# A table moved from gathering to look-up in the first turn of a DLRM tower, and the end of its last turn rebuilt

## The chip, the cores and the metric

The kernel runs on one core of a Trainium2 chip. The metric is the device time of one execution in microseconds (us); lower is better. The kernel before takes 351.15 us, the median of 3 runs (351.14 to 351.32). Its profiled execution took 350.92 us, with a span of 349.1 us between the first and the last instruction.

## The reference, cut to what matters

For each of 2048 samples there is a dense vector of 128 numbers and 26 table rows of 128 numbers, each picked by an id. The 27 vectors' pairwise dot products (351 pairs) and the dense vector go through three layers.

```python
e = jnp.stack([tbl_0[ids[:, 0]], ..., tbl_25[ids[:, 25]]], axis=1)      # (2048, 26, 128)
combined = jnp.concatenate([dense[:, None, :], e], axis=1)              # (2048, 27, 128)
inter = jnp.einsum('bfd,bgd->bfg', combined, combined)[:, iu0, iu1]     # the 351 pairs f < g
h = jnp.concatenate([dense, inter, dense], axis=1)                      # (2048, 607)
h = jnp.maximum(h @ W_top1 + b_top1, 0)                                 # 512
h = jnp.maximum(h @ W_top2 + b_top2, 0)                                 # 256
y = h @ W_top3                                                          # (2048, 1)
```

Fifteen of the tables have 1000 rows (table 24 is one of them), the others 1250, 12500 or 125000. All is float32.

## The kernel before, in words

**Turns.** The batch is cut into TURNS = 8 turns of 256 samples, each with two halves b = 0, 1 of 128 samples. Turn 0 is written out, turns 1 to 7 are a loop on TensorE (L452); on VectorE and ScalarE turn 1 and turn 7 are written out and 2 to 6 are a loop. All order is by hand: each engine has its own program, joined by semaphores.

**Two ways to fetch a row.** Sixteen tables are gathered: for each half and each table GpSimd issues one indirect DMA (L304), 32 a turn and 256 in all, in the order of GATHER_TABLES, into `rows`. They go in packs of PACK = 4 tables (k = 0 to 3); a pack's semaphore is `gathered[b][k]`. TensorE turns the rows of a pack by four transposes (L352) and ScalarE, or VectorE for the odd packs of b = 1, copies the pack from PSUM to `vecT` (L721, L542). The other ten tables (LOOKUP_TABLES, 1000 rows each) lie in SBUF and are looked up: ScalarE copies ids to a PSUM bank (L682), VectorE compares them with row numbers into a one-hot matrix (L534, three buffers), TensorE multiplies it with the table's 8 blocks, as a high and a low part (L336, L337), and ScalarE copies the result to `vecT` (L708).

**Splits.** High and low parts are made in turn 0: per table a copy to the high part (`high_item`, L690), one of the raw table to a bank (`raw_to_bank`, L700) and a subtraction by VectorE (`low_table`, L559). The first four look-ups of turn 0 use the raw float32 table instead (L333).

**Pairs.** `gram` (L364 to L378) multiplies each sample pair's 27 vectors with each other: 64 small matmuls for each of two bank pairs r = 0 (`psT`) and r = 1 (`psG`). ScalarE (q = 0, 1; L729) and VectorE (q = 2, 3; L512) move them as four copies of 27 x 432 to `gsb`. In turn 0, for r = 1, ScalarE moves q = 2, 3 too (L735). Nine DMAs of a triple of columns each (`spread_triple`, L215) lay them out as `terms`: triple t gives HEIGHT[t] partitions.

**Layers.** `high_terms` (L749) and `low_terms` (L586) split the terms; layers 1 to 3 (L392 to L420) of turn t - 1 run on TensorE inside turn t.

**The order of TensorE in a turn** (L453 to L468): look-ups 0 to 6, transposes of packs 0, 1 of b = 0, look-up 7, packs 2, 3, look-ups 8, 9, layer 1's first chunk, gram(b = 0), three chunks of layer 1, packs of b = 1 with layer 2 between (pack 3 of b = 1 ahead of layer 2's last 18 matmuls), gram(b = 1), layer 3.

**The end** (from L470): after gram(7, 1) its copies; then the 9 spreads of b = 1 are issued by SyncE (3), ScalarE (2) and GpSimd (4); meanwhile TensorE multiplies the dense part (12 matmuls, L480 to L482) and 28 matmuls whose result nobody reads (L488). When the spreads have landed, ScalarE makes the high part of the last pairs (L758), TensorE does layers 1 to 3 (L494 on), and the result is stored.

Of the kernel before, what the change touches and what calls it, by code (L numbers as in the profile page):

```python
# [4 lines left out]
P = 128  # L5
D = 128
# [13 lines left out]
FIRST_IDS = [(0, 1), (1, 4), (4, LOOKUPS)]  # L20
# [3 lines left out]
GATHER_TABLES = [t for t in range(TABLES) if t not in LOOKUP_TABLES]  # L24
# [5 lines left out]
PACKS = -(-GATHERS // PACK)  # L30

# [10 lines left out]
HEIGHT = [2, 5, 8, 11, 14, 17, 20, 24, 26]  # L42
TRIPLES = len(HEIGHT)
OFFSET = [sum(HEIGHT[:t]) for t in range(TRIPLES)]

BIAS_ROW = sum(HEIGHT)
assert BIAS_ROW < P
# [6 lines left out]
WARM = 28  # L54
# [11 lines left out]
def build(nc, dense_t, gather_ids, lookup_ids, gather_tables, lookup_tables, w_terms, w2, b2, w3, out):  # L66
# [4 lines left out]
    with ExitStack() as ctx:  # L71
# [15 lines left out]
        h1_low = sbuf("h1_low", [P, CHUNKS1, SPAN], f32r)  # L87
        terms_high = sbuf("terms_high", [P, 2, TERMS, P], f32r)
# [4 lines left out]
        with ExitStack() as early:  # L93
            first_ids = sbuf("first_ids", [P, LOOKUPS, SPAN], i32, stack=early)
# [24 lines left out]
        psT = psum("psT", [P, 2, 512])  # L119
        psG = psum("psG", [P, 2, 512])  # L120
        psM = psum("psM", [P, 2, 512])

        idx_in = [sem(f"idx_in{n}") for n in range(2)]
        first_ids_in = [sem(f"first_ids_in{n}") for n in range(len(FIRST_IDS))]
        first_ids_spread = sem("first_ids_spread")
        ids_in = [sem(f"ids_in{n}") for n in range(2)]
        dense_in = sem("dense_in")
# [35 lines left out]
        SPREAD = 16 * TRIPLES  # L163


        ACT_TRIPLES, POOL_TRIPLES, SP_TRIPLES = [6, 4], [0, 1, 2, 3], [5, 8, 7]
# [10 lines left out]
        def pack_moved(turn, b, k):  # L177
# [5 lines left out]
            return scalar_packs, turn * sum(each) + b * each[0] + S_PACKS[b].index(k) + 1  # L183

# [27 lines left out]
        def spread_triple(queue, b, t, done=None):  # L212

            flat = "p j s -> p (j s)"
            queue.dma_start(terms[OFFSET[t]:OFFSET[t] + HEIGHT[t], b, 0:COLS, :].rearrange(flat),  # L215
                            gsb[ROWS * b:ROWS * b + HEIGHT[t], COLS * t:COLS * (t + 1), :].rearrange(flat))\
                 .then_inc(spread_in[b] if done is None else done, 16)

        @block.sync
        def _(sp):  # L220
# [11 lines left out]
            def spread(turn, b, triples=range(TRIPLES)):  # L232
# [5 lines left out]
                for t in triples:  # L238
                    spread_triple(sp, b, t)
# [5 lines left out]
            for n in (5, 2, 6, 3, 7, 8, 9):  # L245
                load_table(sp, n)
            load_dense(0)
# [6 lines left out]
            sp.dma_start(b2s[:, :], b2).then_inc(constants_in, 16)  # L254
            load_ids(1, 1)
            load_ids(1, 0)
# [692 lines left out]
```

## Time and profile before

| | us |
|---|---|
| median of 3 runs | 351.15 |
| profiled execution | 350.92 |
| its span | 349.1 |
| busy TensorE (matmuls) | 333.3 (95%) |
| busy GpSimd | 245.8 (70%) |
| busy VectorE | 264.2 (76%) |
| busy ScalarE | 196.5 (56%) |

The busy times are those of one profiled execution. Issuing of DMAs by SyncE and ScalarE is not counted as busy. A matmul's duration overlaps the next one's: in a stream of 128x256 matmuls each takes some 283 ns and a new one starts every 0.12 us. The chain that ended last runs 37% of the span through GpSimd's gathers and 41% through TensorE.

### The profile page before, as it was taken

To read this page: it belongs to the slowest core of one execution; us is meant where nothing else is said; L and a number is where in the kernel's file an instruction comes from. 1 tells how busy PE (TensorE), PEld (TensorE's weight loads), DVE (VectorE), ACT (ScalarE), POOL (GpSimd) and SP (SyncE) were. 2 spreads that over 40 slices of the span, in tenths; PEclk is the share of its full clock that TensorE was granted. 3 is DMA by queue.
4 is the path that set the end of the run, shared out by engine and by line. 5 is a ranking of instruction groups with operands and counts; after the bars stand their busy time and mean duration, and the time that the engine had idled before them with its cause. 6 is when DMAs were issued, how large, how long until landed. Compare 5 with 4: busy or idle time off the path is not lost.

```text
span 349.1 us, 10547 instructions
## 1 busy us (share of the span) xinstructions
PE 333.3 (95%) x4338; PEld 322.9 (92%) x4338; DVE 264.2 (76%) x221; ACT 196.5 (56%) x358; POOL 245.8 (70%) x267
## 2 busy tenths in 40 slices
PE   7998779999999999999999999999999999999986
PEld 7797779999999999999999999999899999999986
DVE  7999769996697867976698767968689666964421
ACT  4689968765347444565447544574537544473522
POOL 6777777777777777777777777777777777777020
PEclk9999989999999999999999999999999999999999
DMA  7996324352334333352333423342332523222100
GB/s 289 389 371 210 90 61 110 99 160 61 103 102 129 84 79 96 88 158 57 101 105 81 129 71 95 98 146 62 105 82 80 152 59 100 72 68 55 37 23 2
DMA packets 22509, 38.89 MB, mean 111 GB/s; under 512 B 6892, under 2 KB 11740, under 8 KB 22492
## 3 DMA queue, kind: packets, MB, share of 16 engines
q1 hardware_dynamic: 13762, 21.26, 19.2%
q0 software_dynamic: 8320, 16.83, 18.7%
q10 hardware_dynamic: 410, 0.59, 0.5%
q8 instruction: 9, 0.15, 0.2%
q14 instruction: 8, 0.07, 0.1%
HBM read 35.52 MB, written 0.01 MB: 102 GB/s over the span
## 4 chain that ended last, share of the span: by engine, by line
PE 41%; POOL 37%; issue 13%; DMA 4%; DVE 3%; ACT 1%; DVEq 0%; ACTq 0%; POOLq 0%
POOL rows L304 37%; PE psT L336 9%; PE psT L337 8%; PE psT L374 4%; PE psT L333 4%; PE psG L374 3%; DMA rows<-tbl,idx 3%; DVE onehot L534 2%; PE psM L392 2%; PE psM L397 2%; PE psM L393 2%; PE psT L352 1%; PE psG L352 1%; PE psM L408 1%; PE psM L410 1%
## 5 line engine op out<-in xcount | busy, mean ns | idle before, releaser
L304 POOL DMA_INDIRECT rows<-tbl,idx x256 | 242.9, 949 | 79.4 <-issue 75.9
L534 DVE TENSOR_TENSOR onehot<-psI,row_number 128x2048 fp32r<-128x2048 f32 x79 | 177.3, 2281 | 24.8 <-ACT psI L682 13.3
L336 PE MATMUL psT<-onehot,table_high 128*128 128x256 f32 x608 | 149.3, 287 | 2.6 <-issue 1.9
L337 PE MATMUL psT<-onehot,table_low 128*128 128x256 f32 x608 | 146.8, 283 | 0.0
L336 PEld LDWEIGHTS psT<-onehot,table_high 128*128 128x128 f32 x608 | 116.2, 191 | 4.6 <-issue 3.7
L337 PEld LDWEIGHTS psT<-onehot,table_low 128*128 128x128 f32 x608 | 116.4, 191 | 0.0
L708 ACT ACTIVATE vecT<-psT 128x256 f32<-128x256 f32 x80 | 51.0, 637 | 58.2 <-PE psT L337 51.0
L374 PE MATMUL psT<-vecT 128*59 128x54 f32 x1024 | 32.4, 224 | 2.6 <-ACT vecT L708 1.4
L374 PEld LDWEIGHTS psT<-vecT 128*59 128x59 f32 x1024 | 30.4, 139 | 4.8 <-issue 1.6
L374 PE MATMUL psG<-vecT 128*59 128x54 f32 x1024 | 30.5, 218 | 0.0
L729 ACT ACTIVATE gsb<-psT 27x432 f32<-27x432 f32 x32 | 16.7, 522 | 23.1 <-PE psT L374 19.8
L374 PEld LDWEIGHTS psG<-vecT 128*59 128x59 f32 x1024 | 29.1, 134 | 0.0
L392 PE MATMUL psM<-terms_high,w_high 128*128 128x256 f32 x112 | 28.6, 288 | 0.0
L393 PE MATMUL psM<-terms_high,w_low 128*128 128x256 f32 x112 | 27.9, 282 | 0.0
L512 DVE COPY gsb<-psT 27x432 f32<-27x432 f32 x32 | 19.4, 606 | 11.2 <-PE psT L374 7.9
L592 DVE SCALAR_TENSOR_TENSOR h_low<-psM,h_high 128x256 fp32r<-128x256 f32 x30 | 12.7, 422 | 17.6 <-ACT h_high L762 17.4
L762 ACT ACTIVATE h_high<-psM 128x256 fp32r<-128x256 f32 x30 | 11.5, 384 | 25.5 <-PE psM L397 23.3
L682 ACT ACTIVATE psI<-ids 128x512 f32<-128x512 int32 x35 | 23.4, 669 | 2.1 <-DMA ids<-lookup_ids 2.1
L729 ACT ACTIVATE gsb<-psG 27x432 f32<-27x432 f32 x32 | 16.7, 521 | 9.7 <-PE psG L374 9.5
L392 PEld LDWEIGHTS psM<-terms_high,w_high 128*128 128x128 f32 x112 | 21.3, 190 | 0.4
L721 ACT ACTIVATE vecT<-psG 128x512 f32<-128x512 f32 x32 | 21.3, 741 | 0.0
L393 PEld LDWEIGHTS psM<-terms_high,w_low 128*128 128x128 f32 x112 | 21.3, 190 | 0.0
(82 smaller groups left out, 389.9 us busy)
## 6 DMA issues: line engine op xcount, KB each, us to landing
ids<-lookup_ids SPq DMA_DIRECT2D x35, 256.0 KB
raw_table<-tbl SPq DMA_DIRECT2D x10, 512.0 KB, 10.9
rows<-tbl,idx POOLq DMA_INDIRECT x256, 2.5
raw_w<-w_terms SPq DMA_DIRECT2D x5, 256.0 KB, 15.4
terms<-dense_t SPq DMA_DIRECT2D x8, 128.0 KB
first_ids<-lookup_ids SPq DMA_DIRECT2D x1, 768.0 KB, 8.7
terms<-gsb SPq DMA_DIRECT2D x16, 39.0 KB
terms<-gsb SPq DMA_DIRECT2D x16, 36.0 KB
```

What stands on the lines that cost most here:

```text
L304: pool.indirect_dma_start(out=rows[b][:, s, :], out_offset=None, in_=table, in_offset=bass.IndirectOffsetOnAxis(ap=idx[:, 2 * turn + b, s: ...
L336: pe.matmul(o, table_high[u][:, k, :], hot, start=k == 0, stop=False)
L337: last = pe.matmul(o, table_low[u][:, k, :], hot, start=False, stop=k == BLOCKS - 1)
L374: last = pe.matmul(gram_banks(r)[64 * t:64 * t + PAIR_WIDE, h, g * 2 * VECTORS:(g + 1) * 2 * VECTORS], vecT[:, at:at + 2, :].rearrange("d ...
L392: pe.matmul(o, w1_high[:, j, w], terms_high[:, :, j, :], start=j == 0, stop=False)
L393: pe.matmul(o, w1_low[:, j, w], terms_high[:, :, j, :], start=False, stop=False)
L512: return move(gsb[ROWS * b:ROWS * b + VECTORS, :, at:at + PAIRS].rearrange("f v (h g) -> f v h g", h=2), gram_banks(r)[ROWS * q:ROWS * q + ...
L534: dve.tensor_tensor(onehot[u % HOTS][:, :, :], (psM[:, 0, 0:SPAN] if first and u == 0 else psI[n][:, u % 2, :]) .unsqueeze(1).to_broadcast ...
L682: act.activation(psI[q % 2][:, 0:n, :], ids[q % 2][:, 0:n, :], ACT.Copy).then_inc(ids_spread[q % 2], 1)
L708: act.activation(vecT[:, :, 1 + GATHERS + u], psT[:, u % 2, 0:SPAN], ACT.Copy)\
L721: act.activation(*pack_places(b, k), ACT.Copy).then_inc(moved, 1)
L729: last = move_gram(lambda to, of: act.activation(to, of, ACT.Copy), b, r, q)
```

## The change

- **Early table.** Table 24 is moved to the end of GATHER_TABLES. In turn 0 it isn't gathered (both halves: 2 of 256 gathers fewer) but looked up from raw float32 rows: a 512 KB load, its ids in the first ids' load (4, 11 instead of 4, 10), one more ids copy, one-hot, 8 matmuls with one-hot and raw rows, and a copy, between look-up 9 and gram(0, 0). Pack 3 has three slots in turn 0.
- **ScalarE in turn 0** moves packs 0 to 3 of b = 0 ahead of the copies `high_item(1)` and `raw_to_bank(0)`, and raw_to_bank(2), (3) change place with gram and packs. VectorE, not ScalarE, moves q = 2, 3 of gram(0, 0, 1).
- **Turn 7 written out on TensorE.** Pack 3 of b = 1 has three slots and goes after the first half of layer 2's second chunk; the last gather has its own semaphore and its own transpose and copy, after which only 6 matmuls stand before gram(7, 1).
- **The last pairs.** Triples 5 to 8 of gram(7, 1) no longer go through `gsb` and DMA: each of ScalarE and VectorE copies them in 8 small copies of 96 elements a partition straight from PSUM to `terms`, whose row offsets are changed for it (triple 0 becomes two one-row pieces, so that a spread has 10 DMAs instead of 9 in the other turns). The gsb copies there are 15 x 240 instead of 27 x 432. The spreads issued at the end: GpSimd 3, SyncE 2, ScalarE 1. The dense part and the split of b = 0 are done apart; the idle matmuls (24 instead of 28) come before the dense ones; store_y of turn 6 comes after the last high part.

```diff
-FIRST_IDS = [(0, 1), (1, 4), (4, LOOKUPS)]
+EARLY_TABLES = [24]
+FIRST_IDS = [(0, 1), (1, 4), (4, LOOKUPS + EARLY)]
-HEIGHT = [2, 5, 8, 11, 14, 17, 20, 24, 26]
+HEIGHT = [2, 5, 8, 11, 14, 17, 20, 23, 26]
+OFFSET = [None, 26, 55, 84, 113, 96, 64, 32, 0]
+FIRST_ROWS = [31, 63]
+PIECES = [(0, f, 1, to) for f, to in enumerate(FIRST_ROWS)] + [(t, 0, HEIGHT[t], OFFSET[t]) for t in range(1, TRIPLES)]
-        ACT_TRIPLES, POOL_TRIPLES, SP_TRIPLES = [6, 4], [0, 1, 2, 3], [5, 8, 7]
+        ACT_PIECES, POOL_PIECES, SP_PIECES = [3], [2, 1, 0], [5, 4]
...
+            for e in range(EARLY):
+                sp.dma_start(early_table[e][:, :, :].rearrange("p k d -> p (k d)"), early_tables[e])\
+                  .then_inc(early_in[e], 16)
...
+            def look_up_early(e):
+                pe.wait_ge(lookup_moved, LOOKUPS - 1 + e)
+                pe.wait_ge(early_in[e], 16)
+                pe.wait_ge(early_onehot_ready, e + 1)
+                for k in range(BLOCKS):
+                    last = pe.matmul(psT[:, e % 2, 0:SPAN], early_table[e][:, k, :],
+                                     onehot[(LOOKUPS + e) % HOTS][:, k, :].bitcast(fp32),
+                                     start=k == 0, stop=k == BLOCKS - 1)
+                last.then_inc(early_looked_up, 1)
+            def transpose_last_rows(turn):
+                pe.wait_ge(scalar_gram, turn * 4 + 2)
+                pe.wait_ge(vector_gram, turn * 4 + 2)
+                pe.wait_ge(last_rows_in, 16)
+                pe.transpose(psG[:, 0, 0:P], rows[1][:, LAST_ROWS, :], ident[:, :]).then_inc(pack_ready, 1)
...
-            with pe.Fori(1, TURNS) as turn:
+            with pe.Fori(1, TURNS - 1) as turn:
...
+            layer2(last_turn - 1, 0, SECOND)
+            layer2(last_turn - 1, 1, FIRST)
+            transpose(last_turn, 1, 3)
+            transpose_last_rows(last_turn)
+            layer2(last_turn - 1, 1, SECOND)
+            gram_ready_to_go(last_turn, 1)
+            pe.wait_ge(scalar_packs, TURNS * sum(len(s) for s in S_PACKS) + 1)
+            gram(last_turn, 1)
+            layer3(last_turn - 1)
+            for n in range(WARM):
+                pe.matmul(psI[n % 2][:, 0, :], table_high[0][:, n % BLOCKS, :], onehot[0][:, n % BLOCKS, :],
+                          start=True, stop=True)
...
+        def move_straight(move, t, q):
+            y = q % 2 * VECTORS + COLS * t
+            return move(terms[OFFSET[t]:OFFSET[t] + HEIGHT[t], 1, 0:COLS, ROWS * q:ROWS * (q + 1)]
+                        .rearrange("f v (h g) -> f v h g", h=4),
+                        psTG[ROWS * q:ROWS * q + HEIGHT[t], :, 0:IN_BANK * 2 * VECTORS]
+                        .rearrange("f h (g w) -> f w h g", w=2 * VECTORS)[:, y:y + COLS, :, :])
...
         @block.vector
+            for e in range(EARLY):
+                make_early_onehot(e)
             low_table(0)
             add_w_dense()
             make_onehot(1, 0)
             low_table(1)
             gram(0, 0, 0, True)
             low_table(2)
+            gram(0, 0, 1, True)
+            dve.wait_ge(early_looked_up, EARLY)
+            make_onehot(1, 1)
             low_table(3)
-            make_onehot(1, 1)
...
         @block.scalar
+                if u == MID - 1:
+                    pack(0, 0, 0)
+                    pack(0, 0, 1)
+                    spread_early_ids()
+                    move_lookup(0, MID, True)
+                    for k in range(2, PACKS):
+                        pack(0, 0, k)
...
+            act.wait_ge(early_onehot_ready, EARLY)
+            spread_ids(1, 1)
             raw_to_bank(1)
+            for e in range(EARLY):
+                move_early_lookup(e)
             high_item(RAW - 1)
+            raw_to_bank(2)
             gram(0, 0, 0, True)
...
+                    high_last_dense()
+                    gram(turn, 1, 0, n=COLS * SMALL)
+                    high_last_pairs(0)
+                    gram(turn, 1, 1, n=COLS * SMALL)
...
+                    for piece in ACT_PIECES:
+                        spread_piece(act, 1, piece)
+                    move_y(turn - 1)
+                    gram_straight()
...
+            high_last_pairs(1)
+            store_y(last_turn - 1)
```

## Rows read from the trace of the kernel before

**Rows 1.** Groups by line, whole span: count, busy us, mean ns, idle before.

```profile
L304 POOL DMA_INDIRECT rows<-tbl,idx x256 | 242.9, 949 | 79.4 <-issue 75.9 <-DMA idx<-gather_ids 1.7 <-PE psT L352 1.5
```

**Rows 2.** Windows, TensorE alone, turns 2 to 6 each one window: total length, busy.

```profile
sum 200.13, PE 197.31; mean PE 39.46
```

**Rows 3.** Timeline of TensorE, transposes of b = 1, turns 1, 2, 7.

```profile
84.59 1.08 PE L352 MATMUL psT<-ident,rows 128*128 128x128 f32 x8
...
124.21 0.60 PE L352 MATMUL psT<-ident,rows 128*128 128x128 f32 x4
125.01 0.65 PE L352 MATMUL psT<-ident,rows 128*128 128x128 f32 x4 [0.20 <-DMA rows<-tbl,idx]
...
324.46 0.60 PE L352 MATMUL psT<-ident,rows 128*128 128x128 f32 x4
325.33 0.65 PE L352 MATMUL psT<-ident,rows 128*128 128x128 f32 x4 [0.27 <-DMA rows<-tbl,idx]
```

**Rows 4.** Timeline of TensorE: first matmuls after turns 6 and 7.

```profile
292.33 0.38 PE L336 MATMUL psT<-onehot,table_high 128*128 128x256 f32 x1 [0.29 <-issue]
...
332.03 0.36 PE L480 MATMUL psI<-terms_high,w_high 128*128 128x256 f32 x1
```

**Rows 5.** Timeline of all engines, turn 0: raw look-ups, a table's wait, idle spots.

```profile
6.34 7.14 PE L333 MATMUL psT<-onehot,raw_table 128*128 128x256 f32 x32 [0.58 <-DVE onehot L534]
...
12.65 1.06 ACT L690 ACTIVATE table_high<-raw_table 128x1024 fp32r<-128x1024 f32 x1 [0.74 <-DMA raw_table<-tbl]
...
31.51 1.21 PE L352 MATMUL psG<-ident,rows 128*128 128x128 f32 x8 [1.09 <-ACT vecT L721]
...
37.97 1.94 PE L374 MATMUL psT<-vecT 128*59 128x54 f32 x64 [1.43 <-ACT vecT L708]
```

**Rows 6.** Groups by line and shape, whole span: VectorE and ScalarE work of turn 0.

```profile
L534 DVE TENSOR_TENSOR onehot<-psI,row_number 128x2048 fp32r<-128x2048 f32 x79 | 177.3, 2281 | 24.8 <-ACT psI L682 13.3 <-PE psT L337 11.1 <-ACT psI L786 0.3
...
L721 ACT ACTIVATE vecT<-psG 128x512 f32<-128x512 f32 x32 | 21.3, 741 | 0.0
...
L559 DVE TENSOR_TENSOR table_low<-psM,table_high 128x1024 fp32r<-128x1024 f32 x10 | 12.2, 1218 | 2.5 <-ACT psM L700 2.5
```

**Rows 7.** Timeline of TensorE, end of turn 0, start of turn 1.

```profile
41.58 1.09 PE L352 MATMUL psT<-ident,rows 128*128 128x128 f32 x8
...
44.54 0.66 PE L352 MATMUL psT<-ident,rows 128*128 128x128 f32 x4 [0.77 <-DMA rows<-tbl,idx]
46.33 3.24 PE L374 MATMUL psT<-vecT 128*59 128x54 f32 x64 [1.14 <-ACT vecT L721]
...
51.24 0.39 PE L336 MATMUL psT<-onehot,table_high 128*128 128x256 f32 x1
```

**Rows 8.** Windows, TensorE alone: length, busy, count, granted clock, DMA.

```profile
45.90:49.30 3.40, 2.97 (x61) 0.52 0.26 63
```

**Rows 9.** Timeline of all engines, end of turn 7.

```profile
328.07 1.94 PE L374 MATMUL psT<-vecT 128*59 128x54 f32 x64
...
331.79 1.06 ACT L729 ACTIVATE gsb<-psG 27x432 f32<-27x432 f32 x2 [0.62 <-PE psG L374]
331.79 1.23 DVE L512 COPY gsb<-psG 27x432 f32<-27x432 f32 x2 [0.44 <-PE psG L374]
...
332.87 0.23 ACT L773 ACTIVATE y<-psM 128x64 f32<-128x64 f32 x1
333.11 1.66 ACTq L215 DMA_DIRECT2D terms<-gsb  x2
...
333.65 2.17 POOL L215 DMA_DIRECT2D terms<-gsb  x4 [9.99 <-DVE gsb L512]
...
337.68 0.52 ACT L758 ACTIVATE terms_high<-terms 128x384 fp32r<-128x384 f32 x1 [4.58 <-DMA terms<-gsb]
```

**Rows 10.** Chain that ended last: start, us, what.

```profile
322.71 2.50 DMA rows<-tbl,idx
...
335.32 2.28 DMA terms<-gsb
```

More of the change, by code:

```diff
@@ L87, in build @@
         h1_low = sbuf("h1_low", [P, CHUNKS1, SPAN], f32r)
+        with ExitStack() as early:
+            early_table = [sbuf(f"early_table{e}", [P, BLOCKS, D], stack=early) for e in range(EARLY)]
         terms_high = sbuf("terms_high", [P, 2, TERMS, P], f32r)
@@ L230, in load_dense, with spread @@
                   .then_inc(dense_in, 16)
-            def spread(turn, b, triples=range(TRIPLES)):
+            def spread(turn, b, pieces=range(len(PIECES))):
                 if turn == b == 0:
@@ L265, in ids_and_spreads @@
                     load_ids(turn + 1, 4)
-                spread(turn, 1, range(TRIPLES) if more else SP_TRIPLES)
+                spread(turn, 1, range(len(PIECES)) if more else SP_PIECES)
             def one_turn(turn, more):
@@ L298, in _ @@
                 for b in range(2):
-                    for s, table in enumerate(gather_tables):
+                    for s, table in enumerate(gather_tables if turn else gather_tables[:GATHERS - EARLY]):
                         k = s // PACK
@@ L549, in gram, with gram_straight @@
                 for q in (2, 3):
-                    last = move_gram(dve.tensor_copy, b, r, q)
+                    last = move_gram(dve.tensor_copy, b, r, q, n)
                 last.then_inc(vector_gram, 1)
+            def gram_straight():
+                for t in range(SMALL, TRIPLES):
+                    for q in (2, 3):
+                        last = move_straight(dve.tensor_copy, t, q)
+                last.then_inc(straight, 1)
             def low_table(n):
@@ L648, in one_turn @@
                     make_onehot(turn + 1, 2)
+                else:
+                    low_last_dense()
+                for r in range(2):
+                    gram(turn, 1, r, n=VECTORS if more else COLS * SMALL)
                 if not more:
-                    low_terms(turn, 0)
-                    dve.wait_ge(high_ready, TURNS * 2)
-                    low_last(COLS, TERMS)
-                for r in range(2):
-                    gram(turn, 1, r)
+                    gram_straight()
             one_turn(1, True, True)
@@ L659, in _ @@
             one_turn(TURNS - 1, False)
[L660 to L661 removed]
+            for b in range(2):
+                low_last_pairs(b)
             for c in range(CHUNKS1):
@@ L720, in pack, with copy, gram @@
                 act.wait_ge(pack_ready, turn * (2 * PACKS) + b * PACKS + k + 1)
-                act.activation(*pack_places(b, k), ACT.Copy).then_inc(moved, 1)
-            def gram(turn, b, r, first=False):
+                act.activation(*pack_places(b, k, slots_in_turn(turn, b, k)), ACT.Copy).then_inc(moved, 1)
+            def copy(to, of):
+                return act.activation(to, of, ACT.Copy)
+            def gram(turn, b, r, first=False, n=VECTORS):
                 if r == 0 and not first:
```

193 lines of the change are left out of this document (119 added, 74 removed).

## The prediction

> **What bounds the kernel now.** I read the groups by line first. GpSimd issues 256 gathers; each is busy 949 ns and is followed by 0.30 us of "issue" (75.9 us over 249 of them), and only 1.5 us in all waits for TensorE [rows 1]. So a gather starts every 1.25 us from 3.04 us on, the last at 322.71 us, landing 2.50 us later [rows 10]. 32 of them make 40.05 us, and that is the turn: turns 2 to 6, from first look-up to first look-up, take 200.13 us in all, 40.03 each [rows 2]. The second thing to see in those windows is that TensorE is busy 39.46 us of each. It is no idle partner of GpSimd; it is just a little shorter.
>
> How much shorter, the timeline at the last pack of b = 1 tells. In a stream a pack's four transposes take 4 x 0.11 = 0.44 us; in turn 1 packs 2 and 3 run as one stream (x8 from 84.59 us), TensorE having no wait there [rows 3]. In turn 2 pack 2 starts at 124.21 and pack 3 at 125.01, 0.80 us later, so TensorE waited 0.36 us for the last gather; in turn 7 it is 0.87, a wait of 0.43 [rows 3]. The six such waits (0.36, 0.49, 0.45, 0.42, 0.48, 0.43) sum to **2.63 us**. TensorE's own turn is 40.05 - 0.45 = 39.6 us. This is the number on which the sum turns: whatever the gathers give back, TensorE can follow for only 2.63 us.
>
> The chain then leaves the gathers for good: gram(7, 1) starts at 328.07, its last copies on VectorE at 331.79 (two, 1.23 us), four DMAs of GpSimd take 333.65 to 335.82, the last lands 2.28 us after 335.32, ScalarE's last high part starts at 337.68 and the three layers follow [rows 9, 10]: 349.1 - 337.68 = 11.4 us that the change leaves as they are.
>
> **The gathers.** Two fewer: 2 x 1.25 = 2.5 us. The last lands at 325.21 - 2.5 = 322.7, and now holds only one transpose and one copy, after which 6 matmuls (0.72 us) come before gram. Before, 18 matmuls and a pack stood there: 328.07 - 325.33 = 2.74 us. By the gathers alone gram(7, 1) could start near 322.8 + 0.11 + 0.25 + 0.35 + 0.06 = 323.6. By TensorE's stream it can't, as follows.
>
> **TensorE in turn 0.** It gains one raw look-up: 32 instructions (two look-ups) take 7.14 us [rows 5], so 3.57 us, and loses two transposes (0.22). What can cover it are its idle spots: 1.09 us before packs 2, 3 of b = 0 (waiting for ScalarE's pack copies) and 1.43 before gram(0, 0) [rows 5], 0.77 and 1.14 around the last pack of b = 1, where gram(0, 1) also ran from 46.33 for 3.24 us instead of the 1.94 of the others [rows 7, 9]: the granted clock from 45.9 to 49.3 is 0.52, the level of 1.2 GHz, after a stretch in which TensorE did little but twelve transposes [rows 7, 8].
>
> I place the new order step by step with durations from these rows. The first ids' load grows by 128 KB ahead of seven tables, and ScalarE was waiting for table 5 (12.65, 0.74 us idle) [rows 5], so all shifts by 0.3 us (an estimate from the 413 GB/s of that stretch of the page). One-hot 9 then ends at 33.96, the early one-hot (2.28) at 36.25 [rows 6]; packs 0 to 3 are moved from 29.1 to 32.5 behind look-up 7. The early look-up runs 36.35 to 39.9, its copy ends at 40.9, gram(0, 0) starts at 41.15 (before: 37.97). Transposes of b = 1 from 44.65, two pack copies by ScalarE (0.74 each, less overlap), packs 2, 3, two more copies to 47.95, gram(0, 1) at 48.3 at full clock (before 46.33, at half). Then ScalarE still has raw_to_bank(3) and gram(0, 0, 1) (to 50.0) ahead of r = 1, and VectorE, which now also makes q = 2, 3 of that gram (1.23), one-hot (2.28) and low_table(3) (1.22) [rows 6], ends gram(0, 1, 0) at 51.6. Turn 1's first look-up: **52.0** against 51.24 [rows 7], **+0.8 us**. The bounds: if the idle spots cover all, -0.3; if the half clock comes again in gram(0, 1), 3.24 - 1.94 = 1.3 more and its copies later, +2.3.
>
> **Turns 1 to 7.** TensorE starts turn 1 0.8 later and the gathers run 2.5 earlier, so it never waits for a pack again: -2.63. Earlier one-hots, splits and spreads keep their place relative to TensorE (VectorE is busy 76%, ScalarE 56%). The tenth DMA of each spread costs SyncE some 0.7 us a spread; SyncE is off the path, and high_terms comes some 15 us after the spread. Price if not hidden: 0.7 us in the turn's first pack.
>
> The loop's end moves. Into turn 7 TensorE jumps back with 0.29 us of "issue" (292.33); out of the loop there is none (332.03, in the middle of the matmul before) [rows 4]. Written out, turn 7 has this for nothing: **-0.35**. Bounds: 0 and -0.5 (as against a stall in fetching some thousand instructions more, which turn 0, also written out, does not show).
>
> gram(7, 1): 328.07 - 2.63 - 0.35 + 0.8 = **325.9**. The last row's transpose stands at 325.0 there, 2.2 us after its landing: the gathers have left the path, and the separate last row, worth 2 us by itself, hardly counts.
>
> **The tail, from gram's start G.** Before, VectorE's last copies ended at G + 4.95. A copy of 240 elements instead of 432: 0.61 to about 0.40, by the slope between this and the other copies; two make -0.42: G + 4.53. GpSimd's first DMA starts 0.63 later, its third 1.17 after (four took 2.17 [rows 9]): G + 6.33; landing and wake-up as before (335.32 to 337.68, 2.36): high part at G + 8.7 instead of G + 9.6. **-0.95.** SyncE's second and ScalarE's single DMA were issued earlier and should land earlier. What must not be later: ScalarE, after one DMA issue (0.83 of the 1.66 for two), move_y (0.23) and 8 straight copies. Their price isn't in the trace; between the 64-element copy (0.23) and the 432-element one (0.52) [rows 9] I take 0.27 for 96 elements: G + 4.55 + 0.83 + 0.23 + 8 x 0.27 = G + 7.8, 0.9 us of cover. At 0.52 each they end at G + 9.8, 1.1 us beyond.
>
> The two 27 x 432 copies take 1.23 us on VectorE and 1.06 on ScalarE, some 610 and 530 ns each [rows 9]. The Trainium skill (VectorE: DVE Perf Modes, "The TRN2 errata") has each copy from PSUM pay a fixed part, 120 cycles on VectorE and 172 on ScalarE, and advises against many small tiles, so it speaks against sixteen copies in place of a few; by its figures a straight copy is an estimated 0.22 us on either engine and the large ones 575 and 503 ns, which the rows confirm within 6%. By that rule the eight end still earlier than by mine, and the sum stays.
>
> The idle matmuls end at about G + 6.9, the dense ones at G + 8.3, so TensorE waits 0.9 us for the pairs at full clock (before 1.3).
>
> **Sum.** 349.1 + 0.8 - 2.63 - 0.35 - 0.95 = 346.0 us span. The profiled execution was 1.8 longer than its span (350.92) and 0.2 under the median: **347.9 us**.
>
> **Rivals.**
> - *Turn 0 swallows the look-up* (turn 1 starts by 51.2). Then the gathers bind again just a little: in turn 6 pack 3 lands at 282.8, TensorE would be there at 283.0. 347.9 - 1.0 = 346.9. For it: idle spots of 4.4 us against 3.35 of work; against it: the one-hot is 2.28 us of a VectorE that is full to 36 us.
> - *Half clock again in gram(0, 1).* For it: TensorE idles again around 46 to 48 us, waiting for pack copies [rows 7, 8]; against: the early look-up and gram fill the time before. +1.5: 349.4.
> - *Straight copies are dear* (0.52 each): +1.1, 349.0.
> - *Slower: turn 0 hands all on.* One-hot, look-up and copy in a row, 2.28 + 3.57 + 0.52 (priced as ScalarE's 432 elements), nothing hidden: +6.4 on turn 1's start. Since TensorE has only 2.63 of waits after it, that is paid in full: 351.15 - 3.93 + 6.4 = 353.6. It decides from +3.9 on, all the gains together. For it: engines pass turn 0's work by semaphores, with VectorE and ScalarE both full; against it: pack copies now come earlier, and gram(0, 1) has 2 us to regain.
> - *No effect*: what is won at the end is lost in turn 0 (+3.2 to +4.6), 351.
>
> The Trainium skill (TensorE: Matmul & The Clock Gate, "HAM oscillation") warns that gaps in TensorE's stream bring the half clock back; the trace agrees with one such stretch, clock 0.52 [rows 8]. It is the second rival.
>
> **How the numbers follow.** Forecast 0.52 (own range 347.0 to 348.8), swallowed 0.13, half clock 0.14, dear copies 0.08, no effect 0.06, slower 0.07. The range 346.4 to 349.8 leaves out the last two and a little on either side. A measurement of this kernel can tell about 0.2% (0.7 us): faster 0.87, same 0.06, slower 0.07.
>
> **What would show it.** Turn 1's first look-up at 52.0; turns of 39.6 us; no wait of TensorE for "DMA rows" after turn 0 and packs 2, 3 of b = 1 in one stream of x7 or x8; gram(7, 1) at 325.9; the last high part 8.7 us after it, released by a spread's DMA and not by a copy. Wrong: turns still of 40.05 us (then GpSimd binds), a clock under 1 between 46 and 50 us, or ScalarE's last straight copy ending within 0.1 us of the high part.

## The result, and the profile after

The changed kernel takes **350.14 us** (median of 9 runs, 349.19 to 351.12) against 351.14 us for the kernel before, a ratio of **0.9973 [0.9964, 0.9983]**. A second measurement of the same kernel beside the first experiments gave 349.38 against 350.82 us, 0.9951 [0.9938, 0.9963]. So it is faster, by 1.0 to 1.4 us (0.3 to 0.5%), where 3.2 were forecast. The first measurement lies above the forecast of 347.9 us and above its range, which went up to 349.8; the second lies inside the range. The profiled execution took 350.23 us, its span 348.4 instead of 346.0.

Windows of TensorE alone, turns 2 to 6, each from first look-up to first look-up (window, length, busy time and matmuls, granted clock, DMA share, GB/s):

```profile
94.66:134.58 39.92, 39.52 (x537) 1.00 0.36 98
134.58:174.11 39.53, 39.24 (x537) 1.00 0.35 96
174.11:213.68 39.57, 39.23 (x536) 1.00 0.36 97
213.68:253.32 39.64, 39.31 (x536) 1.00 0.36 101
253.32:292.51 39.19, 39.19 (x536) 1.00 0.36 94
```

They sum to 197.85 us, where they were 200.13 [rows 2]. TensorE is busy 39.2 to 39.5 us of each, and the five gaps of 0.36 to 0.49 us in which it waited for a gather are gone: TensorE is the bound, at 39.53 to 39.64 us in turns 3 to 5, as forecast (39.6). Turn 2 has 39.92, with a gap of 0.3 us inside gram(2, 1). The last of them, 39.19, is the turn out of which no jump leads.

Timeline of TensorE, turn 0 and the start of turn 1 (start, duration, engine, line, operation, tiles, forms, count; in brackets the idle time before and what ended it, `issue` being time in which the engine waited for nothing that the profile shows):

```profile
15.54 7.15 PE L363 MATMUL psTG<-onehot,raw_table 128*128 128x256 f32 x32 [1.82 <-issue]
...
37.33 3.69 PE L376 MATMUL psTG<-onehot,early_table 128*128 128x256 f32 x16
...
41.72 3.68 PE L426 MATMUL psTG<-vecT 128*59 128x54 f32 x128 [0.70 <-ACT vecT L824]
...
48.76 3.29 PE L426 MATMUL psTG<-vecT 128*59 128x54 f32 x112 [0.78 <-ACT vecT L837]
52.39 0.64 PE L426 MATMUL psTG<-vecT 128*59 128x54 f32 x16 [0.34 <-issue]
52.96 0.39 PE L366 MATMUL psTG<-onehot,table_high 128*128 128x256 f32 x1
```

Turn 1 begins at 52.96 us; 52.0 was forecast, 51.24 it was [rows 7]. The third raw look-up starts at 15.54 us, when its table has landed (14.21 before). The last gram of the turn falls into two pieces with 0.34 us of "issue" between them; such a stop inside a stream is called a gap below. The window 45.90 to 49.30, half clock before [rows 8], now reads 1.00:

```profile
45.90:49.30 3.40, 2.16 (x32) 1.00 0.23 58
```

The chain that ended last, in turn 1 and at the end (start, duration, what):

```profile
76.80 3.61 PE psTG L426 x128
...
89.51 1.87 PE psTG L426 x62
91.80 2.12 PE psTG L426 x63
...
327.97 3.69 PE psTG L426 x128
334.33 2.60 DMA terms<-gsb
```

gram(1, 1) stands in two pieces as well (89.51 and 91.80), with 0.4 us between them and records missing; it takes 0.80 us longer than its neighbours. gram(7, 1) starts at 327.97, 0.10 us earlier than before (328.07 [rows 9]). The timeline of the other engines after it:

```profile
332.55 2.16 DVE L593 COPY terms<-psTG 17x96 f32<-17x96 f32 x8
332.59 1.65 SPq L242 DMA_DIRECT2D terms<-gsb  x2
332.60 0.71 ACTq L242 DMA_DIRECT2D terms<-gsb  x1
333.14 1.68 POOL L242 DMA_DIRECT2D terms<-gsb  x3 [11.12 <-DVE gsb L586]
333.66 2.00 ACT L840 ACTIVATE terms<-psTG 17x96 f32<-17x96 f32 x8
...
337.03 0.52 ACT L891 ACTIVATE terms_high<-terms 128x384 fp32r<-128x384 f32 x1 [1.36 <-DMA terms<-gsb]
```

The eight straight copies of ScalarE end at 335.66. It then waits 1.36 us for the last spread, and the high part starts at 337.03: 9.06 us after G, if G is the start of gram(7, 1). 8.7 was forecast, 9.61 it was.

So of the 2.4 us by which the span missed, 0.96 arose ahead of turn 1, 0.86 in turn 1 (41.70 us; 40.84 before, and the forecast changed nothing in that turn), 0.3 in turn 2, nothing in turns 3 to 7, and 0.36 in the tail. In turn 1 the gap in gram(1, 1) is 0.80 us of the 0.86.

### The profile page after: what moved, and what is told of

Read it like the earlier page. It is cut to its first block, busy times and chain, and to the rows that moved or that the text cites. A ratio compares the mean times of both kernels' runs of the same rounds, so it can differ in the third digit from the quotient of the medians.

```text
span 348.4 us, 10596 instructions
## 1 busy us (share of the span) xinstructions
PE 334.9 (96%) x4348; PEld 324.6 (93%) x4348; DVE 268.7 (77%) x232; ACT 197.2 (57%) x367; POOL 244.5 (70%) x264
## 4 chain that ended last, share of the span: by engine, by line
PE 89%; DVE 4%; issue 3%; DMA 2%; ACT 1%; POOL 0%; DVEq 0%; ACTq 0%; POOLq 0%
PE psTG L366 20%; PE psTG L367 19%; PE psTG L426 17%; PE psTG L397 7%; PE psM L444 4%; PE psTG L363 4%; PE psM L449 4%; PE psM L445 4%; DVE onehot L615 3%; PE psM L460 2%; PE psM L461 2%; PE psM L462 2%; PE psTG L376 1%; DMA first_ids<-lookup_ids 1%; DMA terms<-gsb 1%
## 5 line engine op out<-in xcount | busy, mean ns | idle before, releaser
L366 PE MATMUL psTG<-onehot,table_high 128*128 128x256 f32 x608 | 149.2, 287 | 3.1 <-issue 1.7
L367 PE MATMUL psTG<-onehot,table_low 128*128 128x256 f32 x608 | 146.7, 283 | 0.0
L366 PEld LDWEIGHTS psTG<-onehot,table_high 128*128 128x128 f32 x608 | 116.2, 191 | 5.1 <-issue 3.4
L367 PEld LDWEIGHTS psTG<-onehot,table_low 128*128 128x128 f32 x608 | 116.4, 191 | 0.0
L819 ACT ACTIVATE vecT<-psTG 128x256 f32<-128x256 f32 x80 | 50.9, 637 | 57.6 <-PE psTG L367 54.8
L426 PEld LDWEIGHTS psTG<-vecT 128*59 128x59 f32 x2048 | 57.6, 134 | 5.0 <-ACT vecT L824 1.1
L426 PE MATMUL psTG<-vecT 128*59 128x54 f32 x2048 | 60.1, 218 | 2.0 <-ACT vecT L837 0.8
L840 ACT ACTIVATE gsb<-psTG 27x432 f32<-27x432 f32 (+1 forms) x66 | 33.8, 512 | 32.6 <-PE psTG L426 28.4
L586 DVE COPY gsb<-psTG 27x432 f32<-27x432 f32 (+1 forms) x62 | 36.7, 593 | 16.8 <-PE psTG L426 14.8
L837 ACT ACTIVATE vecT<-psTG 128x512 f32<-128x512 f32 (+1 forms) x50 | 33.8, 728 | 7.8 <-PE psTG L397 7.4
```

What stands on the lines that cost most here:

```text
L366: pe.matmul(o, table_high[u][:, k, :], hot, start=k == 0, stop=False)
L367: last = pe.matmul(o, table_low[u][:, k, :], hot, start=False, stop=k == BLOCKS - 1)
L426: last = pe.matmul(gram_banks(r)[64 * t:64 * t + PAIR_WIDE, h, g * 2 * VECTORS:(g + 1) * 2 * VECTORS], vecT[:, at:at + 2, :].rearrange("d ...
L586: return move(gsb[ROWS * b:ROWS * b + n, 0:n, at:at + PAIRS].rearrange("f v (h g) -> f v h g", h=2), gram_banks(r)[ROWS * q:ROWS * q + n, ...
L819: act.activation(vecT[:, :, 1 + GATHERS + u], psT[:, u % 2, 0:SPAN], ACT.Copy)\
L837: act.activation(*pack_places(b, k, slots_in_turn(turn, b, k)), ACT.Copy).then_inc(moved, 1)
```

## The experiments

All times are medians of the runs of 5 rounds (4 to 12 runs), taken beside the kernel before on the same chip; in brackets behind a ratio stands its 95% interval. From the one trace of each kernel I read the start of turn 1 (S1), the length of turn 1, G, and the start H of the last high part as H - G.

**The same kernel again**, as the measure of scatter.

> The changed kernel once more, for a second trace and to stand beside the others on one chip. Theory (TensorE has become the bound, so that whatever turn 0 and turn 1 lose is handed on to the end, since no wait for gathers is left to absorb it): 349.2 to 351.1 us again, and where the span differs from 348.4 us, the start of turn 1's first look-up (52.96 us in the first trace) and the length of the small stalls inside gram(1, 1) and gram(2, 1) (0.8 and 0.3 us there) account for the difference. Rival (the spread comes from the end, that is from when the spreads of the last pairs land): turn 1's first look-up and gram(7, 1) stand at the same time to 0.2 us and the span differs by what comes after.

349.38 us, 0.9951 [0.9938, 0.9963]; S1 52.09, turn 1 41.95, G 327.38, H - G 9.29. The third raw look-up started at 14.99 here, 0.55 us earlier than in the first trace, S1 came 0.87 earlier and G 0.59: the landing of a table varies from one execution to the next, and with no wait left on TensorE most of it reaches the end. Gram(1, 1) has its gap again (0.74 us).

**Each half alone.** `early_only` is the kernel before with the early table and turn 0's new orders, with the old end; `tail_only` is the changed kernel without the early table (and without the waits that belong to it):

```
-EARLY_TABLES = [24]
+EARLY_TABLES = []
```

> The kernel before with the early table alone, in turn 0's new order of ScalarE and VectorE; the end and TensorE's loop over turns 1 to 7 as before. Theory (TensorE bound: waits of 2.63 us go, turn 0 costs 1.7): span 0.9 lower, 350.2 us, if gram(1, 1) has no stall here; 351.0 if the stall comes from the early table's longer program of turn 0. Rival (gathers bind the kernel and two fewer give 2.5 us): 348.7.

> The rebuilt end and the new order of ScalarE in turn 0 alone: no early table, all 256 gathers. Theory (each side of the change is bound by its own engine): the last gather lands at 325.2 as before, the separate last row lets gram(7, 1) start 1.0 us after it, at 326.2 instead of 328.07, and the end after gram gives 0.5: span 346.7, 348.5 us, that is faster than the changed kernel, and the early table is what costs. Rival (TensorE's turn 7 written out costs instruction stalls in turns 1 and 2, seen as gaps inside gram): those gaps appear here too, 0.8 and 0.3 us, but the gathers' waits absorb most of them: still 348.5 to 349. Other rival (the rebuilt end needs the early table): no faster than 350.5.

`early_only`: 349.48 us, 0.9959 [0.9944, 0.9973]; S1 52.04, turn 1 40.78, G 326.91, H - G 9.44. `tail_only`: 350.65 us, 1.0003 [0.9989, 1.0016]; G 327.31, H - G 9.68. So the gain of the changed kernel comes with the early table; the new end alone shows none, where 348.5 us were expected. In `tail_only` TensorE waits for the gathers as before (in turn 2 below), and G is 35.38 us behind turn 7's start, TensorE's own time (35.40 to 35.46 in `nine` and the changed kernel): the last row by itself could give nothing there. In turn 1 it has a wait which the kernel before lacks:

```profile
125.25 0.65 PE L397 MATMUL psTG<-ident,rows 128*128 128x128 f32 x4 [0.24 <-DMA rows<-tbl,idx]
...
66.83 0.63 ACT L876 ACTIVATE terms_high<-terms 128x512 fp32r<-128x512 f32 x1 [1.09 <-DMA terms<-gsb]
...
68.13 1.23 PE L397 MATMUL psTG<-ident,rows 128*128 128x128 f32 x8 [0.71 <-ACT vecT L835]
...
333.67 3.21 DMA terms<-gsb
```

ScalarE waits 1.09 us for a spread, its pack copies come late, and TensorE idles 0.71 us ahead of the transposes. The last line is of the chain: the last landing takes 3.21 us here.

**How much room TensorE had, before and after.** Three matmuls of 128x256 more, whose output nobody reads, at the head of turns 1 to 7 (0.36 us a turn, 2.5 in all), in both kernels:

```
+if not first and u == 0:
+    for n in range(3):
+        pe.matmul(o, table_high[u][:, 0, :], onehot[u % HOTS][:, 0, :], start=True, stop=True)
```

> The kernel before with three more matmuls (128x256, in the bank that look-up 0 then overwrites) at the head of each of turns 1 to 7: 21 x 0.12 = 2.5 us more work for TensorE. Theory (GpSimd's gathers bind this kernel, TensorE has some 0.43 us of waiting in each turn): the waits before the last pack shrink from 0.43 to about 0.07 us and the time rises by 0 to 0.4 us, 351.0 to 351.2 on this chip. Rival (TensorE binds already): +2.5 us, 353.3.

> The changed kernel with the same three matmuls at the head of each of turns 1 to 7. Theory (TensorE binds it, no wait is left): +2.5 us over the changed kernel, 351.9 if that is 349.4 on this chip. Rival (something else, as the landing of the last spreads or of gathers, sets the end): +0 to +1 us.

`pad_after`: 352.01 us, 1.0049 [1.0036, 1.0062]; turns of 39.9 us and no wait for a gather, 2.6 us more than the changed kernel's second measurement (3.4 by the ratios): TensorE is the bound. `pad_before` should have hidden 0.36 us in each wait of some 0.44, but took 352.98 us, 1.0067 [1.0054, 1.0080]: +2.36. Its turns 2 to 6 are 40.2 to 40.4 us, the waits for gathers are still there (0.28 to 0.43, and 1.1 in turn 1), and the last gather starts at 324.66 instead of 322.71 [rows 10]. So TensorE did not become the bound; the gathers became slower. Timelines of GpSimd and VectorE in it show how:

```profile
70.64 0.94 POOL L304 DMA_INDIRECT rows<-tbl,idx  x1 [0.30 <-issue]
71.89 1.74 POOL L304 DMA_INDIRECT rows<-tbl,idx  x1 [0.30 <-issue]
73.93 0.96 POOL L304 DMA_INDIRECT rows<-tbl,idx  x1 [0.30 <-issue]
...
71.58 1.22 DVE L580 TENSOR_TENSOR w_low<-raw_w,w_high 128x1024 fp32r<-128x1024 f32 x1
```

A gather issued at 71.89, while VectorE subtracts two operands in SBUF (71.58 to 72.80), takes 1.74 us instead of 0.94. In later turns one gather a turn takes 1.23 to 1.36 us, each issued while VectorE's low_terms runs; in the kernel before the gather issued there comes later in low_terms and takes 0.94 to 1.03. In `pad_before` each lengthened gather ends 0.80 to 0.83 us after the VectorE instruction beside which it was issued, while one issued just ahead of such an instruction keeps its 0.94. Summed over all gathers, what exceeds 1.25 us a piece is 3.2 us here and 0.8 in the kernel before. The Trainium skill (SBUF — State Buffer, "SBUF: two separate sides") calls the port pair that VectorE and GpSimd share an exclusive lock, held for a whole instruction, also by a VectorE operation with two SBUF inputs against a GpSimd operation that reads SBUF. The rows above agree. That the coincidence is the cause is read from the traces; no run moved it alone.

**Is it the loads ahead of turn 0?** `ids_apart` loads the early table's ids by a DMA of their own behind the tables, `ids_split` all ids from the seventh on:

```
-FIRST_IDS = [(0, 1), (1, 4), (4, LOOKUPS + EARLY)]
+FIRST_IDS = [(0, 1), (1, 4), (4, LOOKUPS), (LOOKUPS, LOOKUPS + EARLY)]      # ids_apart
+FIRST_IDS = [(0, 1), (1, 4), (4, 6), (6, LOOKUPS + EARLY)]                  # ids_split
```

> The changed kernel, but the early table's ids (128 KB) are loaded by a DMA of their own behind all tables, so that the first ids' load ahead of table 5 has its old size. Theory A (the larger load of ids is why tables 5 and 2 landed 1.3 us later, and TensorE hands that on): turn 1's first look-up comes 1.0 to 1.3 us earlier than in the changed kernel and the time is 1.0 to 1.3 us lower, some 349.0. Theory B (the bytes cost only their share, 0.3 us; the rest is how the first loads happen to run in that execution): 0.3 us lower, 349.8, within the noise of the changed kernel.

> The changed kernel, with the first ids' load cut in two: ids of look-ups 4, 5 (256 KB) ahead of table 5, the others (640 KB, the early one with them) behind table 6. Tables 5 and 2 then have 640 KB less ahead of them, 1.5 us at the 413 GB/s of that stretch. Theory (turn 0 is bound by the landing of tables 5 and 2, and since TensorE binds the rest, what turn 0 wins reaches the end): the third raw look-up starts at 13.6 to 13.9 us (look-up 1 ends there) instead of 15.0 to 15.5, turn 1 starts 1.0 to 1.4 us earlier, 348.2 us. Rival (VectorE's chain of one-hots and subtractions in turn 0 takes over at once): 0.3 us or less. Other rival (the gathers bind again, as turn 1 then starts before 51.2): gains stop at 1.2 us.

`ids_apart`: 349.19 us, 0.9954 [0.9938, 0.9970]; S1 51.43, turn 1 41.69, G 326.18. `ids_split`: 349.28 us, 0.9952 [0.9938, 0.9966]; third raw look-up at 13.79, S1 51.70, turn 1 41.85, G 326.98. The start of turn 1 comes forward by 0.4 to 0.7 us against the second measurement, where 1.0 or more was expected, and the time of the whole stays where that was (349.38). The trace of `ids_apart` does reach G 1.2 us earlier; its median doesn't show it. Turn 1 stays 0.9 to 1.1 us longer than in `early_only` in both, and that is what has to be found.

**Is it the written-out last turn?** `no_peel` puts turn 7 back into TensorE's loop (`pe.Fori(1, TURNS)`), with the last pack in one piece.

> The changed kernel with turn 7 back in TensorE's loop: pack 3 of b = 1 with four slots in its old place and no last row of its own; early table, straight copies and the rest of the end stay. Theory A (writing turn 7 out is what brings the 0.5 to 0.8 us stall into gram(1, 1), while its gain is the 0.35 us at the loop's end and a wait of 0.4 us for the last gathers): gram(1, 1) takes 3.46 us, turn 1 40.8 us instead of 41.7, span and time equal to the changed kernel's within 0.3 us. Theory B (the stall belongs to a TensorE that never waits, whatever the program's layout): gram(1, 1) stays at 4.0 to 4.3 us and the time is 0.7 us above the changed kernel's.

348.98 us, 0.9964 [0.9951, 0.9977]; turn 1 42.41, gram(1, 1) 3.88, G 327.56, H - G 8.15. The gap in gram(1, 1) is there without the written-out turn (0.42 us), and so is the wait in turn 1, larger. The turn before the last takes 39.53 us here, 39.19 with turn 7 written out: the 0.35 us at the loop's end is real, though the medians don't show it. Timelines of ScalarE and TensorE:

```profile
67.13 0.63 ACT L856 ACTIVATE terms_high<-terms 128x512 fp32r<-128x512 f32 x1
69.24 0.63 ACT L856 ACTIVATE terms_high<-terms 128x512 fp32r<-128x512 f32 x1 [1.48 <-DMA terms<-gsb]
...
70.54 1.24 PE L397 MATMUL psTG<-ident,rows 128*128 128x128 f32 x8 [1.10 <-ACT vecT L815]
```

**The tenth DMA.** This is the wait to take away. In turn 1 SyncE issues the spreads of both grams of turn 0 in a row, ten DMAs each, from 50.56 to 65.95 us in the changed kernel, nine each before (48.04 to 62.45), and ScalarE's second terms_high waits for the last of them. In the changed kernel's own trace (timelines of SyncE, ScalarE and TensorE):

```profile
50.56 7.44 SPq L242 DMA_DIRECT2D terms<-gsb  x10
58.67 7.28 SPq L242 DMA_DIRECT2D terms<-gsb  x10
...
68.99 0.63 ACT L878 ACTIVATE terms_high<-terms 128x512 fp32r<-128x512 f32 x1 [0.35 <-DMA terms<-gsb]
...
67.39 1.03 PE L397 MATMUL psTG<-ident,rows 128*128 128x128 f32 x8
70.32 1.23 PE L397 MATMUL psTG<-ident,rows 128*128 128x128 f32 x8
```

What this wait costs TensorE is read from the distance between the two streams of transposes. It is 2.93 us here, 3.22 in the second trace, up to 4.03 in `no_peel`, and 2.78 in `nine` and `early_only`: 0.15, 0.44 and 1.25 us. The variant `nine` joins triple 0's two one-row pieces into one DMA with a stride over partitions, in all spreads but the last:

```
+WHOLE = [(t, 0, HEIGHT[t], OFFSET[t]) for t in range(TRIPLES)]
+part = terms[FIRST_ROWS[0]:FIRST_ROWS[1] + 1:ROWS, b, 0:COLS, :] if t == 0 else terms[to:to + n, b, 0:COLS, :]
```

`nine_split` has this and the ids of `ids_split`.

> The changed kernel with the two one-row pieces of triple 0 laid by one DMA (destination partitions 31 and 63) in every spread but the last one, so that a spread has 9 DMAs again instead of 10. Theory (in turn 1 the split of turn 0's b = 1 terms waits for the last DMA of that spread, which SyncE issues 2 x 0.73 us later than with nine, and TensorE's packs 2, 3 queue behind it: 0.3 to 1.1 us lost in the first part of turn 1 in all five traces with ten DMAs, 0 in the three with nine): ScalarE's wait for DMA terms is gone, first look-up to gram(1, 0) takes 23.8 us, and the time is 0.5 to 0.8 us under the changed kernel's. Rival (SyncE's chain hangs on when it starts, 2.5 us later than before, and one DMA less in each of two spreads is too little): wait and time as in the changed kernel.

> As nine, with the first ids' load cut in two as in ids_split. Theory (the split won 0.6 us at the start of turn 1 but that wait took it back; with nine DMAs it is kept): 0.5 us under nine, 348.2 us on a chip where the kernel before takes 350.7. Rival (SyncE's chain of spreads still sets turn 1): equal to nine.

`nine`: 348.36 us (347.63 to 350.52), 0.9928 [0.9905, 0.9950]; S1 51.95, turn 1 40.79, G 325.94, H - G 9.46. `nine_split`: 348.31 us, 0.9920 [0.9907, 0.9933], so the ids' split adds nothing here either. G is the 325.9 of the forecast. The two terms_high follow each other, the transposes come 2.78 us apart, and no gram has a gap from turn 1 on:

```profile
66.99 1.15 ACT L889 ACTIVATE terms_high<-terms 128x512 fp32r<-128x512 f32 x2
...
66.38 1.03 PE L408 MATMUL psTG<-ident,rows 128*128 128x128 f32 x8
69.16 1.03 PE L408 MATMUL psTG<-ident,rows 128*128 128x128 f32 x8
```

The interval of `nine` overlaps that of the second measurement, but not that of the first. The pair `ids_split` and `nine_split` (0.9952 [0.9938, 0.9966] and 0.9920 [0.9907, 0.9933]) differs in the tenth DMA alone, and its intervals are apart: 1.1 us. Neither trace of this pair has a gap in gram(1, 1), and the wait accounts for turn 1: the streams of transposes are 3.95 and 2.78 us apart, turn 1 takes 41.85 and 40.78. Against the changed kernel's first trace more went than the wait: turn 1 is 0.91 us shorter in `nine`, of which the wait is 0.15 and the gap in gram(1, 1) the rest.

In `nine` the gathers come back. In turn 6 TensorE waits for one again, 0.37 us (283.85 - 283.04 - 0.44), and so it does in all four kernels with nine DMAs and the new end:

```profile
283.04 0.60 PE L408 MATMUL psTG<-ident,rows 128*128 128x128 f32 x4
283.85 0.65 PE L408 MATMUL psTG<-ident,rows 128*128 128x128 f32 x4 [0.21 <-DMA rows<-tbl,idx]
```

The last gather starts at 321.54 us in it and at 321.07 in the changed kernel, 1.2 and 1.6 us earlier than before (322.71 [rows 10]), where two gathers fewer should have given 2.5: here too some gathers are lengthened beside VectorE, the longest 1.75 us. Whoever shortens TensorE's part further meets GpSimd first.

**The gaps inside grams, and the tail.** `shifted` is the changed kernel with 64 repeats of a wait that has long been met ahead of the first look-up; they do nothing but move TensorE's later instructions. `nine_shifted` is the same on `nine`, `nine_further` has 96 of them on `nine`, `shifted_half` 32 on the changed kernel. By the profile's count of instructions two waits make one: 64 add 32 instructions, 96 add 48, 32 add 16.

```
-            pe.wait_ge(rest_zeroed, 1)
+            for n in range(64):
+                pe.wait_ge(rest_zeroed, 1)
```

> As nine, with 64 waits more in TensorE's program, on a semaphore that is long up, just before the first look-up: nothing changes but the place of all later instructions in memory (4 KB on). Theory (the small stalls inside gram(0, 1) and gram(1, 1), at matmuls 112 and 62 to 118, with all inputs ready, are TensorE's instructions coming late, and belong to their place in the program): they move to other matmuls or vanish, gram(0, 1) and gram(1, 1) change by 0.3 us or more against nine. Rival (they come from something that happens at that time, as a transfer or a copy in the same banks): same places and sizes as in nine.

> The changed kernel with 64 repeated waits (long met) before TensorE's first look-up, which move its later instructions to other addresses; the spreads keep their ten DMAs. In the changed kernel's trace gram(1,1) took 4.26 us against 3.46 in the kernel before, with every input ready. Theory A, the gaps inside the matmul streams hang on where the instructions lie: they go or move to another gram (gram(1,1) 3.46 to 3.5 us), and the time falls by 0.8 to 1.2 us, to a ratio of 0.993 to 0.9945, without nine DMAs. Theory B, they hang on the DMA work of SyncE's ten-DMA spreads at that time: gram(1,1) stays at 3.9 to 4.3 us, and the ratio stays at 0.995 to 0.9973. Under both, ScalarE's wait for its second spread in turn 1 (0.3 to 1.5 us, none with nine DMAs) is still there.

> Nine DMAs in each spread but the last, and 96 repeated waits before TensorE's first look-up instead of 64 (about 48 instructions more than in nine, 16 more than in nine_shifted). Theory: the last spread of the kernel lands beside one 16 KB transfer of the instruction queue, whose place in time hangs on how many instructions TensorE has had. From gram(7,1)'s start G that transfer runs 7.21 to 8.17 us in nine (last high part G + 9.46), 5.95 to 7.27 in nine_shifted (G + 8.87), 4.81 to 5.77 in shifted (G + 8.09); so here it starts at about G + 5.3 and ends at 6.3, and the last high part stands at G + 8.1 to 8.2; span about 345.1, time 346.4 us, ratio 0.986 to 0.987. Rival, the landing of the last spread varies by itself: the last high part falls anywhere from 8.1 to 9.7, 9.0 being the mean of the traces, and the ratio stays at 0.9885. The longer run of waits may delay the first two raw look-ups by up to 1.3 us, which the wait for the third table (at about 15 us) takes up.

> The changed kernel with 32 repeated waits before the first look-up (some 16 instructions), half of what shifted has. Theory (the instruction transfer beside the last landing): it starts at about G + 5.5 (G + 6.10 in the changed kernel, 4.81 in shifted) and ends near 6.5 to 6.8, so the last high part stands at G + 8.1 to 8.5 instead of 9.06; time 0.5 to 0.9 us under the changed kernel's 349.4 to 350.1: 348.6 to 349.2 us, ratio 0.993 to 0.9945. Rival, no tie between them: the last high part anywhere from 8.1 to 9.7 and the ratio 0.995 to 0.9975. ScalarE's wait for its second spread in turn 1 may be there or not; the streams of gram(0,1) and gram(1,1) show whether their gaps go with a shift too.

The column gram(1, 1) goes from its first matmul to the next stream's; 3.46 us is a gram without a gap.

| kernel | us | ratio | gram(1, 1) | G | 16 KB transfer, from G | H - G |
|---|---|---|---|---|---|---|
| changed | 350.14 | 0.9973 | 4.26 | 327.97 | 6.10 to 7.45 | 9.06 |
| tail_only | 350.65 | 1.0003 | 3.47 | 327.31 | 7.43 to 8.55 | 9.68 |
| nine | 348.36 | 0.9928 | 3.46 | 325.94 | 7.21 to 8.17 | 9.46 |
| shifted_half | 348.37 | 0.9936 [0.9916, 0.9957] | 3.46 | 326.07 | 6.53 to 7.48 | 9.09 |
| nine_shifted | 347.12 | 0.9885 [0.9871, 0.9899] | 3.46 | 325.60 | 5.95 to 7.27 | 8.87 |
| ids_apart | 349.19 | 0.9954 | 3.95 | 326.18 | 5.93 to 6.90 | 8.51 |
| nine_further | 347.33 | 0.9910 [0.9896, 0.9924] | 3.46 | 325.99 | 4.39 to 5.39 | 8.09 |
| shifted | 347.87 | 0.9914 [0.9888, 0.9940] | 3.91 | 327.33 | 4.81 to 5.77 | 8.09 |
| no_peel | 348.98 | 0.9964 | 3.88 | 327.56 | 10.40 to 11.36 | 8.15 |

The next to last column is one transfer of the queue that the profile calls "instruction". The DMA view of the changed kernel from 334.07 to 335.42 us has it, with the spreads in flight (packets, MB, share of the 16 engines' time); the same view of `shifted` from 332.1 to 333.1 has it too, before the last landing begins:

```profile
q8 instruction: 1, 0.02, 6.3%
```
```profile
q8 instruction: 1, 0.02, 6.0%
```

And the last row of the chain in `shifted` and in `nine_further`, against 2.60 us in the changed kernel and 3.21 in `tail_only`:

```profile
333.69 1.63 DMA terms<-gsb
```
```profile
332.35 1.62 DMA terms<-gsb
```

The order in the table is plain. Where the transfer ends before G + 6 or begins after the landing, H is at G + 8.09 to 8.15 (three kernels); where it ends between 6.9 and 8.55, H stands 1.1 to 1.6 us behind its end (all others, and the four further traces with the new end as well, H at 8.64 to 9.43). `nine_further` was made to put the transfer ahead of the landing, and its H came at G + 8.09 where 8.1 to 8.2 was expected; its time did not follow, 347.33 us where 346.4 was expected. `shifted_half` shows that I can't yet say where a given shift puts the transfer: half the waits of `shifted` moved it later, not earlier, but H followed it (9.09). The Trainium skill (Runtime: NRT & Kernel Launch, "Instruction fetch mechanics") has each engine's instructions fetched by DMA in blocks of 16 KiB, 256 instructions, and calls the cost of crossing a block mostly hidden. The size agrees (16,384 bytes a transfer). The cost here was 0.4 to 1.6 us in H - G, as the fetch fell beside the one landing that everything waits for. By what path it holds the landing up, no run shows.

What isn't settled: the gaps in the grams. Neither expectation on them held: `nine_shifted` has the same gram(1, 1) as `nine`, and `shifted` kept a gap in it (0.45 us) and yet became faster. `shifted` had 3.50 us for gram(0, 1), where the changed kernel had 4.05, but 3.91 for gram(1, 1); `shifted_half` had none in turns 0 to 2 with all ten DMAs, and two of 0.2 us later; `nine` none from turn 1 on without a shift, `nine_further` one of 0.4 in turn 7. In gram(1, 1) there is a gap in six of the nine traces with ten DMAs and in none of the seven with nine, but gram(0, 1) has one in traces of either kind (0.5 us in `early_only`, with nine). So neither the place of the instructions nor the DMAs of the spreads decides by itself. Nor do the times follow the traces to the last tenth: `nine_further` has a trace 0.3 us shorter than `nine_shifted` (345.5 and 345.8) and the higher median. And since a shift moves both the gaps and the last landing, what either gives in the medians isn't told apart.

**The best version** is `nine_shifted`, 347.12 us (346.97 to 347.67), 4.0 us under the kernel before and 2.3 to 3.0 under the changed one; `nine`, 348.36 us, is the part of it that needs no chosen number of idle waits, though its last landing, too, hangs on where the transfer falls.

## Why the prediction was wrong

*The bound, and what the gathers give back* (-2.63): right for the changed kernel. In turns 2 to 6 there is no wait for a gather, and the turns without a gap take 39.5 to 39.6 us. The reading beneath it, 1.25 us a gather and 0.45 us of room for TensorE, was too simple: `pad_before` shows that gathers are slower in another phase to VectorE, so TensorE's room was not free, and the last gather came 1.6 us earlier instead of 2.5. That the changed kernel doesn't feel this is in part luck: it starts turn 2 late. `nine`, which starts turn 1 where the forecast put it, waits 0.37 us in turn 6.

*Turns 1 and 2 at TensorE's own time, with nothing lost*: **the step that failed.** The sum has no term for them, and they lost 0.86 and 0.3 us of the 2.4. Two things were in it.

- *The tenth DMA* ("SyncE is off the path", "high_terms comes some 15 us after the spread", price if not hidden 0.7 us in the turn's first pack) was put at nothing. In turn 1 both spreads of turn 0 are issued one behind the other from 50.56 us on, and ten DMAs take 7.4 us, so that the second lands when ScalarE wants it: waits of 0.3 to 1.5 us in eight of the nine traces with ten (the ninth is `pad_after`, where the reader comes later), none in the seven with nine. I had read the distance in a later turn and used it for turn 1, the one turn where the spreads start late. The wait cost TensorE 0.15 us in the first trace of the changed kernel and 0.44 in the second. Taking the DMA out gave 1.0 us by the medians (349.38 to 348.36), 0.8 by the ratios and 1.1 in the pair with the ids split, and turn 1 fell from 41.70 and 41.95 to 40.79, since the gap went with it.
- *Gaps in the grams of turns 1 and 2* (0.80 and 0.33 us in the first trace) were not among the steps. The bound for a "stall in fetching" was put at the loop's end, where there is none. In size this is the larger of the two in both traces. With the 0.5 us in gram(0, 1), below, gaps make 1.7 of the 2.4 us in the first trace, and what causes them stays open.

*Turn 0* (S1 at 52.0): right in mechanism, 0.96 us short in size in the first trace and 0.1 in the second. The ids' larger load was put at 0.3 us, and the third raw look-up came 1.3 us later than before in one trace, 0.8 in the other; the early look-up at 37.33 instead of 36.35. The rest is the gap in gram(0, 1), 0.5 us, which the forecast had not. The 0.1 us of the second trace is luck: gram(0, 1) started 0.33 us ahead of the forecast (47.97 against 48.3), and the gap took that back.

*The loop's end* (-0.35): right, 39.19 against 39.53 to 39.64.

*The tail* (-0.95): the copies are as forecast: eight straight ones in 2.00 us on ScalarE (0.25 each, forecast 0.27) and 2.16 on VectorE, three DMAs of GpSimd in 1.68, the last issued at G + 6.36 (forecast 6.33). Landing and wake-up were taken at 2.36 us "as before", and took 2.70, of which 2.60 to the landing. `shifted` and `nine_further` show 1.63 and 1.62 to the landing, and H - G of 8.09: the tail is worth -1.5 undisturbed and -0.55 as it happens. The landing was the term mis-sized, and it can go either way.

*The sum itself*: 346.0 + 1.8 + 0.2 is 348.0, not 347.9; this changes nothing.

*Half clock again, dear copies*: didn't come; the granted clock is 1.00 from 45.9 to 49.3 us and in turns 2 to 6. *Swallowed, no effect, slower*: none as described. What came was like "no effect" in size alone.

## What to carry to other kernels

When a change removes the last waits of an engine, nothing hides small delays any more: look in the first turn, not in the steady ones, at each queue of DMAs that gets longer, and take the distance from its last landing to its reader there. The room of one engine, read beside another's steady pace, is not free either: that pace can depend on the phase between them. And of a landing that ends the critical path, look at what else the DMA engines carry in that microsecond, instruction transfers among it.

## What the runs showed of the hardware

- Where a 16 KB transfer of the instruction queue fell beside the last small SBUF to SBUF spread, the landing took 2.05 to 3.2 us instead of 1.6. Code that has nothing to do with the end, 32 instructions more at the start in `shifted` and 48 in `nine_further`, took that away.
- A gather issued while VectorE works on two SBUF operands ends 0.80 to 0.83 us after that VectorE instruction: it takes 1.74 us instead of 0.94 in the extreme of `pad_before`.
- Streams of 128x54 matmuls stopped for 0.2 to 0.8 us while the profile shows nothing that they waited for; where they do differs between kernels that differ only in waits at the start.
